# DLRM tower on one core: dot products in eight parts, all transposes among the lookups, three roundings moved from DVE to ACT

### What is the reference?

```python
e = jnp.stack([tbl_0[ids[:, 0]], tbl_1[ids[:, 1]], ..., tbl_25[ids[:, 25]]], axis=1)
combined = jnp.concatenate([dense_features[:, None, :], e], axis=1)      # 2048 x 27 x 128
interactions = jnp.einsum('bfd,bgd->bfg', combined, combined)
interactions_flat = interactions[:, iu, ju]                              # 351 pairs
z = jnp.concatenate([dense_features, interactions_flat], axis=1)
h = jnp.concatenate([z, dense_features], axis=1)
h = jnp.maximum(h @ W_top1 + b_top1, 0.0)                                # 607 -> 512
h = jnp.maximum(h @ W_top2 + b_top2, 0.0)                                # 512 -> 256
y = h @ W_top3
```

### What was edited?

The dot products of a tile are cut into eight parts (four of each subtile) with other PE work behind each part: layer 1's four column blocks behind the first four, and halves of the *next* tile's first two lookups behind the last four. All eight groups of transposes now stand ahead of lookups 3 to 10 of their tile. Layer 2 follows lookups 3 and 4, not 1 and 2. ACT makes the high parts of z, dense and h1 (h1's as a second activation from PSUM), and DVE only subtracts. The ids for the one-hots are loaded in two halves. The order in which DVE visits its pieces changes a little: its output and z pieces now stand among the one-hots. `split_dense` stays ahead of the second half of h1 and of the next tile's one-hots 11 to 43.

```diff
-ALONE = NO - len(GROUPS)
+ALONE = NO - GT
-LAYER2_AFTER = (1, 2)
+LAYER2_AFTER = (3, 4)
+EARLY = 2
+IDS_HALF = 5
+PLACE_AT = 8
+OUTPUT_AT, SPLIT_Z_AT = 24, 36
+ROUND_Z_AFTER = 7
...
             def tile(t, early, last):
-                for k in range(2 if early else 0, NO):
+                for k in range(EARLY, NO):
                     if k >= ALONE:
-                        transposes(t, 0, k - ALONE, False)
+                        transposes(t, (k - ALONE) // len(GROUPS), (k - ALONE) % len(GROUPS), False)
                     lookup(t, k, False)
                     if k in LAYER2_AFTER and not early:
                         layer2(t - 2, LAYER2_AFTER.index(k))
-                first_dot_products(t, False, not last, early)
-                for part in range(PARTS):
-                    dot_products(t, 1, [part], False)
-                    if part % 2 == 1 and not last:
-                        layer1(t - 1, 2 + part // 2, early)
+
+                def between(part):
+                    if not last and part < N1:
+                        layer1(t - 1, part, early)
+                    if not last and part >= N1:
+                        c0 = part % 2 * (KC // 2)
+                        lookup(t + 1, (part - N1) // 2, False, c0, c0 + KC // 2)
+
+                dot_products_and(t, False, between)
...
+                    act.activation(h1_hi[:, n, :].rearrange("p (s j i) -> p j s i", s=SUBS, j=QUADS),
+                                   ps.rearrange("p (j s i) -> p j s i", s=SUBS, j=QUADS), ACT.Relu,
+                                   bias=b1_sb[:, n:n + 1]).then_inc(h1_highs, 1)
...
             def tile(t, first_mlp, last):
-                for k in range(NO):
-                    if k == ALONE:
+                for k in range(EARLY, NO):
+                    if k == PLACE_AT:
                         place_dense(t)
                     if k >= ALONE:
-                        save_transposes(t, 0, k - ALONE)
+                        transposed_group(t, k - ALONE, last)
                     save_lookup(t, k)
+                    if k == ROUND_Z_AFTER:
+                        round_z(t - 1, first_mlp)
+                save_gram(t, 0, 0, False)
                 if not last:
-                    take_ids(t + 1, 0)
-                save_first_gram(t, False)
+                    save_h1(t - 1, 0, first_mlp)
+                save_gram(t, 0, 1, False)
                 if not last:
-                    take_ids(t + 1, 1)
-                    save_h1(t - 1, 0, first_mlp)
-                for bank in range(BANKS_G):
-                    save_gram(t, 1, bank, False)
+                    save_h1(t - 1, 1, first_mlp)
+                save_gram(t, 1, 0, False)
+                save_gram(t, 1, 1, False)
                 if last:
                     save_h1(t - 1, 0, False)
-                save_h1(t - 1, 1, first_mlp)
+                    save_h1(t - 1, 1, False)
+                    round_dense(t, False)
+                else:
+                    for k in range(EARLY):
+                        save_lookup(t + 1, k)
+                    round_dense(t, False)
...
             def split_dense(t, first):
-                dve.wait_ge(dense_landed, t * 16 + 16)
                 if not first:
                     dve.wait_ge(layer1_done, t * (N1 // 2))
-                split(d_hi[:, :], d_lo[:, :], d_in[:, :], dense_highs, t + 1).then_inc(dense_split, 1)
+                dve.wait_ge(dense_highs, t + 1)
+                dve.tensor_tensor(d_lo[:, :], d_in[:, :], d_hi[:, :], ALU.subtract).then_inc(dense_split, 1)
...
             def tile(t, early, last):
-                onehots(t, range(RING, UNITS), False)
+                onehots(t, range(RING, PER_TABLE * IDS_HALF), False)
+                dve.wait_ge(ids_half_landed[1], t * 16)
+                onehots(t, range(PER_TABLE * IDS_HALF, OUTPUT_AT), False)
                 if not early:
                     output(t - 2)
+                onehots(t, range(OUTPUT_AT, SPLIT_Z_AT), False)
                 split_z(t - 1, early)
+                onehots(t, range(SPLIT_Z_AT, UNITS), False)
                 if not last:
                     first_onehots(t + 1)
                 split_h1(t - 1, 0)
```

More of the change, by code:

```diff
@@ L166, in tower @@
         ids_oh_landed = sem("ids_oh_landed")
+        ids_half_landed = [sem(f"ids_half_landed{n}") for n in range(2)]
         dense_landed = sem("dense_landed")
@@ L171, in tower @@
         ids_taken = sem("ids_taken")
+        gathers_begun = sem("gathers_begun")
         table_highs = sem("table_highs")
-        gathers_begun = sem("gathers_begun")
         ident_zeroed = sem("ident_zeroed")
@@ L242, in load_dense, with load_ids_oh @@
                              ).then_inc(dense_landed, 16)
[L244 to L247, removed]
+            def load_ids_oh(t, half):
+                a, b = ((0, IDS_HALF), (IDS_HALF, NO))[half]
+                sp.dma_start(ids_oh[:, a:b, :].rearrange("p n b -> p (n b)"),
+                             ids_flat[bass.ds(t, 1), a * TILE:b * TILE].rearrange("o n -> (o n)")
+                             .partition_broadcast(P)).then_inc(ids_half_landed[half], 16)
             def collect_pairs(t, first, last):
@@ L279, in _ @@
                 if n == NO + 2:
-                    sp.wait_ge(onehots_made, UNITS)
-                    load_ids_oh(1)
+                    for half, b in enumerate((IDS_HALF, NO)):
+                        sp.wait_ge(onehots_made, PER_TABLE * b)
+                        load_ids_oh(1, half)
                 stage(n)
@@ L285, in tile @@
                 if not (first or last):
-                    sp.wait_ge(onehots_made, t * UNITS + UNITS)
-                    load_ids_oh(t + 1)
+                    for half, b in enumerate((IDS_HALF, NO)):
+                        sp.wait_ge(onehots_made, t * UNITS + PER_TABLE * b)
+                        load_ids_oh(t + 1, half)
                 collect_pairs(t, first, last)
@@ L343, in transposes, with lookup @@
                 mm.then_inc(transposed, 1)
-            def lookup(t, k, first):
-                if first:
+            def lookup(t, k, first, c0=0, c1=KC):
+                if first and c0 == 0:
                     pe.wait_ge(raw_split, k + 1)
-                if not (first and k < 2):
+                if not (first and k < 2) and c0 == 0:
                     pe.wait_ge(lookups_saved, t * NO + max(k - 1, 0))
-                for c in range(KC):
+                for c in range(c0, c1):
                     unit, at = PER_TABLE * k + c // UNIT, c % UNIT
@@ L440, in layer2, with dot_products_and @@
                                           w2_lo[:, c, :]) for c in range(N1)], ready).then_inc(layer2_done, 1)
[L442 to L450, removed]
+            def dot_products_and(t, first, between):
+                for part in range(SUBS * PARTS):
+                    dot_products(t, part // PARTS, [part % PARTS], first)
+                    between(part)
             pe.wait_ge(consts_made, 2)
@@ L455, in _, with between_first @@
                 if k >= ALONE:
-                    transposes(0, 0, k - ALONE, True)
+                    transposes(0, (k - ALONE) // len(GROUPS), (k - ALONE) % len(GROUPS), True)
                 lookup(0, k, True)
             pe.wait_ge(ct_zeroed, 1)
-            first_dot_products(0, True, False, False)
-            for part in range(PARTS):
-                dot_products(0, 1, [part], True)
-                if part % 2 == 1:
-                    lookup(1, part // 2, False)
+            def between_first(part):
+                lookup(1, part // PARTS, False, part % PARTS * UNIT, (part % PARTS + 1) * UNIT)
+            dot_products_and(0, True, between_first)
             def tile(t, early, last):
-                for k in range(2 if early else 0, NO):
+                for k in range(EARLY, NO):
                     if k >= ALONE:
-                        transposes(t, 0, k - ALONE, False)
+                        transposes(t, (k - ALONE) // len(GROUPS), (k - ALONE) % len(GROUPS), False)
                     lookup(t, k, False)
@@ L521, in take_ids, with transposed_group @@
                                .rearrange("p o f -> p (o f)"), ACT.Copy).then_inc(ids_taken, 1)
+            def transposed_group(t, n, last):
+                s, g = divmod(n, len(GROUPS))
+                save_transposes(t, s, g)
+                if g == len(GROUPS) - 1 and not last:
+                    take_ids(t + 1, s)
             def save_lookup(t, k):
@@ L557, in save_h1, with round_z, round_dense @@
                                    bias=b1_sb[:, n:n + 1]).then_inc(h1_saved, 1)
[L559 to L564, removed]
+                    act.activation(h1_hi[:, n, :].rearrange("p (s j i) -> p j s i", s=SUBS, j=QUADS),
+                                   ps.rearrange("p (j s i) -> p j s i", s=SUBS, j=QUADS), ACT.Relu,
+                                   bias=b1_sb[:, n:n + 1]).then_inc(h1_highs, 1)
+            def round_z(t, first, last=False):
```

(73 more changed lines are left out.)

### What did one profiled run look like?

The page is one execution under the profiler, slowest core; times in us unless marked ns, Lnnn a source line. Parts: engine busy times, 40 slices in busy tenths (PEclk is TensorE's granted clock), DMA queues, the critical chain, the costliest instruction groups (busy, mean ns, idle before and its releaser), DMA issues.

```text
span 378.2 us, 14938 instructions
## 1 busy us (share of the span) xinstructions
PE 331.2 (88%) x6321; PEld 316.1 (84%) x6321; DVE 291.3 (77%) x517; ACT 153.8 (41%) x251; POOL 240.5 (64%) x251
## 2 busy tenths in 40 slices
PE   0666677999899978999999999999999999994885
PEld 0656666998799967999899989998999989994884
DVE  4999869997389963999499976998499939970154
ACT  2343741455333533245434553255325542453101
POOL 6778647777777377772777577776777577730110
PEclk9999996999999999999999999999999999997699
DMA  6866672633262323622162315332352317210310
GB/s 201 223 202 170 196 227 66 207 91 129 57 226 69 111 52 118 174 56 95 51 221 74 118 49 203 92 91 73 137 153 55 117 50 234 62 36 5 148 33 1
DMA packets 27956, 44.18 MB, mean 117 GB/s; under 512 B 17054, under 2 KB 18876, under 8 KB 27925
## 3 DMA queue, kind: packets, MB, share of 16 engines
q1 hardware_dynamic: 20117, 27.88, 23.0%
q0 software_dynamic: 7808, 15.84, 15.8%
HBM read 33.21 MB, written 10.49 MB: 116 GB/s over the span
## 4 chain that ended last, share of the span: by engine, by line
PE 80%; DVE 8%; issue 5%; DMA 5%; ACT 1%; SPq 0%; DVEq 0%; ACTq 0%
PE ps_o L357 40%; PE ps_m L388 18%; PE ps_g L377 14%; PE ps_t L342 7%; DVE onehot L644 4%; DMA shared<-in_tbl 3%; DVE tab_lo L623 3%; DMA ids_oh<-in_ids_flat 1%; ACT tab_hi L504 1%; PE ps_o L427 1%; PE ps_t L427 0%; DVE h_lo L619 0%; SPq L238 0%; DVE h L631 0%; DVE h L633 0%
## 5 line engine op out<-in xcount | busy, mean ns | idle before, releaser
L311 POOL DMA_INDIRECT rows<-in_tbl,ids_now x210 | 203.8, 970 | 86.3 <-issue 62.2
L644 DVE TENSOR_TENSOR onehot<-ids_oh,rowid 128x512 fp32r<-128x512 uint16 x352 | 220.5, 699 | 8.9 <-DMA ids_oh<-in_ids_flat 8.6
L357 PE MATMUL ps_o<-onehot,tab_hi 125*128 125x256 f32 x704 | 176.7, 290 | 22.6 <-DVE tab_lo L623 22.6
L357 PE MATMUL ps_o<-onehot,tab_lo 125*128 125x256 f32 x704 | 172.8, 285 | 0.0
L357 PEld LDWEIGHTS ps_o<-onehot,tab_hi 125*128 125x128 f32 x704 | 135.9, 193 | 24.8 <-DVE tab_lo L623 12.9
L357 PEld LDWEIGHTS ps_o<-onehot,tab_lo 125*128 125x128 f32 x704 | 136.1, 193 | 0.0
L525 ACT ACTIVATE ct<-ps_o 128x256 f32<-128x256 f32 x88 | 61.3, 697 | 104.0 <-PE ps_o L357 104.0
L377 PE MATMUL ps_g<-ct 128*32 128x27 f32 x4096 | 55.2, 199 | 17.5 <-issue 15.2
L377 PEld LDWEIGHTS ps_g<-ct 128*32 128x32 f32 x4096 | 46.3, 113 | 27.4 <-issue 23.4
L540 ACT ACTIVATE gram<-ps_g 128x432 f32<-128x432 f32 x32 | 30.3, 947 | 60.7 <-PE ps_g L377 59.6
L511 ACT ACTIVATE ct<-ps_t 128x512 f32<-128x512 f32 x64 | 42.1, 688 | 4.9 <-PE ps_t L342 4.9
(11 more groups left out here) (68 smaller groups left out, 266.5 us busy)
## 6 DMA issues: line engine op xcount, KB each, us to landing
scratch<-gram SPq DMA_DIRECT2D x8, 864.0 KB, 3.8
shared<-in_tbl SPq DMA_DIRECT2D x11, 448.0 KB
ids_oh<-in_ids_flat SPq DMA_DIRECT2D x7, 704.0 KB
rows<-in_tbl,ids_now POOLq DMA_INDIRECT x210
scratch<-gram SPq DMA_DIRECT2D x8, 416.0 KB, 4.7
shared<-scratch SPq DMA_DIRECT2D x85, 27.0 KB
d_in<-in_dense SPq DMA_DIRECT2D x8, 128.0 KB
shared<-in_w SPq DMA_DIRECT2D x4, 256.0 KB
```

The costliest lines, as they stand in the source:

```text
L311: pool.indirect_dma_start(rows[:, s, k, :], None, tables[n], bass.IndirectOffsetOnAxis(ap=ids[:, s, k:k + 1], axis=0)).then_inc(rows_lande ...
L357: mm = pe.matmul(ps_o[:, k % 2, 0:TILE], tab[0:KR, k, c, :], onehot[0:KR, unit % RING, at, :], start=(c == 0 and part == 0), stop=(c == KC ...
L644: dve.tensor_tensor(onehot[:, unit % RING, :, :], ids_oh[:, k, :].unsqueeze(1).broadcast_to(shape), rowid[:, c:c + UNIT].unsqueeze(2).broa ...
```

### What were the times without the change?

| What | Before |
|---|---|
| median of three runs | 379.94 us (379.84 to 380.08) |
| profiled execution, its span | 380.08 us, 378.2 us |
| busy PE / DVE / ACT / POOL | 331.2 / 291.3 / 153.8 / 240.5 us |
| granted PE clock, mean | 0.977 |
| 185 to 230 us: busy PE / DVE / ACT / POOL of 45.0 us | 44.43 / 34.14 / 19.59 / 32.52 us |
| start of table 0's lookup on PE, two tiles running | 149.16 us and 189.56 us |
| chain that ended last | PE 80%, DVE 8%, issue 5%, DMA 5% |

### What happened to the run time?

Change in run time: +13.2%.

| What | Before | After |
|---|---|---|
| median (range) | 380.01 us (379.84 to 380.27) | 430.56 us (428.91 to 431.31) |
| ratio, 95% interval | 1 | 1.132 (1.129 to 1.136) |
| busy PE / DVE / ACT / POOL | 331.2 / 291.3 / 153.8 / 240.5 us | 350.7 / 271.7 / 173.2 / 301.7 us |
| granted PE clock, mean | 0.977 | 0.944 |
| all gathers, summed | 237.3 us | 298.4 us |

The account below looks back on a forecast made before the run. The prediction took PE to bound the kernel, with DVE's order deciding: +10.5 us over steady tiles, +3 and -3 us for tiles 1 and 0, -1.3 us of issue gaps, the end even; about +9 us, 389 us, range 379 to 397.

Parts of the forecast that it names:

- PE bounds the kernel, and what decides is the order on DVE: Mid-kernel: PE works 44.4 of 45.0 us, its work only reordered; DVE, nearly level with PE among the lookups, decides.
- The 33 one-hots start late, 3.5 us after the last dot product, and lookups end 27.5 us after it: DVE's one-hots behind split_dense, which waits for ACT's rounding: lookups end at E + 27.5 us, against 27.0 us before.
- The stretch of dot products goes from 13.4 to 15.4 us: Per tile: loses 1.8 us of transposes, gains 1.5 + 2.9 us of layer 1 and half lookups, less 0.6 us.
- The sum over tiles: Steady tiles: +2.5 us a tile, counted as +10.5 us in all.
- Issue gaps shrink, -1.3 us: PE's "issue" gaps within dot products, 15.2 us in all, shrink where slow matmuls stand between parts in first passes.
- Tile 1's lookups start late and cost 3 us, tile 0's dot products save 3: First tiles: tile 1's late lookups, +3 us; tile 0's dot products without their transposes, -3 us.
- The end: ACT's extra roundings of h1 cost 2 us, hidden transposes give it back: Kernel end: 2 us for ACT's added h1 roundings, returned by transposes now hidden.
- The way to the other side: DVE, relieved of 2 us a tile, keeps the ring full, PE saturated, gaps gone: about 376 us; chance of faster 0.13.

### Why was the prediction wrong in size, and what cost the 50 us?

The prediction said slower, 389 us (379 to 397); the change gave 430.6 us against 380.0. **The main cause of the outcome is the new order of work, through two effects. DVE's runs of one-hots shut out one gather in each tile for 9 to 12 us, which made POOL the engine that sets the time of a tile; and the order makes PE wait for one-hots and for ACT's stores.** With the moves alone (DVE rounding as before) the kernel took 431.3 us, with the roundings alone 386.6 us. On the changed kernel, waits of DVE for its own one-hots, which let the gathers in, gave 412.0 us, 18.6 us less; letting them in another way, with z's third chunk worked over all 128 rows instead of 95, gave 413.5 us. Rounding dense early and putting the output and z pieces behind the one-hots, on the kernel with DVE's waits, gave 394.8 us, 17.2 us less again. The last 13.5 us are argued from that kernel's trace and not shown by an edit: a tile takes 2.0 us more than before (PE idles 1.1 us more, in waits for ACT's stores, and the same matmuls take 0.9 us more), and the end of the kernel 3.5 us more. The direction of the forecast held, but its reason accounts for a part of the loss only, and even with the gathers let in the time was above the range.

- **"PE bounds the kernel, and what decides is the order on DVE": this step failed.** It followed PE, DVE and ACT and left POOL out. A gather takes 0.94 us and 0.30 us to the next, so 30 of them take 37.5 us of a tile of 40.6: 3 us of slack on an engine that shows 64% busy. In the changed kernel one gather for each run of one-hots lasted 9.1 to 12.1 us. Over POOL's work for tiles 2 to 6 these add 9.8 us a tile, smaller holds 0.8 us and waits for ids 1.0 us: 49.1 us, and the mean tile is 49.0 us (from tile 2's first gather to tile 7's). POOL runs behind over two tiles of 44.5 us, and in the next PE stands up to 9.4 us at once for rows, falls to the lower clock and needs 56 to 58 us.
- **What holds a gather.** It reads its row numbers from SBUF, and every one-hot reads two SBUF tiles. In the kernel before, a gather issued 0.14 us into a one-hot took 1.36 us: it got in when that one-hot ended. In the changed kernel it did not get in for the 13 to 18 one-hots that followed, and ended 0.8 us after DVE's run. With z's low parts moved so that the run was 11 one-hots long, the same gather took 6.65 us; with a wait of DVE for itself inside the run, 3.11 us. The run alone does not do it: with z's third chunk worked over all 128 rows, a gather issued at the same point of the same 19 one-hots took 1.29 us instead of 12.14. In the kernel before, DVE waited for ids between z's 95 rows and the next one-hots, 0.43 us in one tile, and the gather issued right behind that pause took 1.24 us. The Trainium skill, SBUF — State Buffer, section "Who interferes with whom", says that a DVE instruction with two SBUF inputs contends with a GpSimd instruction that reads SBUF. The case of 1.36 us agrees with that. The Trainium skill, same page, section "Summary: rules for kernel authors", has the second to issue wait until the first finishes; the gather of 12.14 us waited for 18 instructions more, and there the measurement decides.
- **"The 33 one-hots start late, 3.5 us after the last dot product, and lookups end 27.5 us after it": right.** They started 3.6 us after it (216.04 us against 212.48), and the lookups ended 27.6 us after it. What this is worth was taken from sums, though. With dense rounded early it gave back 8.8 us, 1.2 us a tile. With the outputs and z also put behind the one-hots it was 17.2 us, so the early start is partly lost again at those pieces.
- **"The stretch of dot products goes from 13.4 to 15.4 us": under-sized, it took about 17.** With the transposes gone, nothing covers ACT's store of the last lookup, and PE waits 0.8 us for it ahead of the first part. The three half lookups between parts took 1.15 us each, where 0.96 was counted. So a tile without missing rows took 44.5 us, where 42.9 was forecast. PE's wait for the store behind the last part lies within the 27.6 us. The sum over tiles was off as well: 2.5 us over the loop's five tiles is 12.5 us, and it had 10.5.
- **"Issue gaps shrink, -1.3 us": right way, too small.** They fell from 15.2 to 6.7 us, which drowned in the rest. That the slow matmuls between the parts are the reason is not shown.
- **"Tile 1's lookups start late and cost 3 us, tile 0's dot products save 3": the first right, the second not.** From the end of tile 0's dot products to the end of tile 1's lookups it took 23.9 us against 21.0. Tile 0's dot products, from the end of its lookups, took 18.2 us against 17.3; why they saved nothing stays open.
- **"The end: ACT's extra roundings of h1 cost 2 us, hidden transposes give it back": under-sized.** PE's last waits for d_lo and h_lo rose from 0.9 and 1.5 to 2.5 and 2.2 us, 2.3 us together. But from the end of the last dot products to the end of the kernel it took 31.1 us against 26.5, as PE's work there also took 2.5 us more, at a granted clock of 0.82 instead of 0.91. The last dot products themselves took 12.6 us against 14.3, so 1.7 us came back. With the roundings alone that end took 31.0 us.
- **The way to the other side (DVE's relief keeps the ring full, 376 us)** did not come near: DVE's busy time did fall by 19.6 us, and PE waited 7.3 us for one-hots where it had waited for none.

### What carries over to other kernels?

Count what each engine needs per tile, with the time between its instructions: POOL at 64% busy had 3 us of slack in 40.6. Before a move, look at what it puts beside what: an order in which DVE pauses where a gather would otherwise be held is part of what makes a kernel fast, and busy shares do not show it. When a transfer's issue suddenly lasts ten times its usual time, look at the other engines for a run that ends just where it does.

### What did the runs show of the hardware?

- A gather that reads its row numbers from SBUF can be kept out by a chain of DVE instructions with two SBUF inputs for the whole chain: 6.65 us under 11 one-hots, 9.1 to 12.2 us under 15 to 19, and 17.1 us in one case. It ends 1.50 us after the start of the chain's last one-hot, or at the next wait of DVE for its own work (3.11 us with a wait every fourth one-hot).
- A one-element memset between the instructions does not break the chain: the one-hots still started 0.61 us apart.
- It happened behind z's low parts in all 24 cases of the four kernels with an unbroken run there and a gather issued into it, and in none of the six tiles where it could be seen once the 95-row instruction covered 128 rows. Behind a pause of DVE between the 95 rows and the one-hots (0.43 us) it did not happen either: 1.24 us. Why fewer rows should matter, and why a first gather after a wait for ids was shut out at times without them, stays open. That DVE's second SBUF input is the reason is argued, not shown: a one-hot with one SBUF input was not tried.
- Gathers and one-hots otherwise fall into step: a gather comes every 1.25 us and a one-hot takes 0.60 to 0.65 us, so every second one-hot starts with a gather and is recorded 0.05 us longer.
